# Dropping tied entries at a nucleus threshold: one replacing pass over the tile in place of a running count

**Profiler page.** The page is one execution under the profiler, slowest core; times in us unless marked ns, Lnnn a source line. Parts: engine busy times, 40 slices in busy tenths (PEclk is TensorE's granted clock), DMA queues, the critical chain, the costliest instruction groups (busy, mean ns, idle before and its releaser), DMA issues.

```text
span 2093.1 us, 27167 instructions
## 1 busy us (share of the span) xinstructions
PE 1674.2 (80%) x8358; PEld 1260.7 (60%) x8476; DVE 1850.1 (88%) x4393; ACT 1420.7 (68%) x1619; POOL 1295.5 (62%) x2395
## 2 busy tenths in 40 slices
PE   2649999959999999999554958945999599999991
PEld 1317777747777777777322746733776477777770
DVE  4869999999999999995648999999999999999967
ACT  2657777748888888883647847844887488887821
POOL 0266566526666666661248867888788888888812
PEclk9869999979999999999966989977999799999995
DMA  4005555525555555555101212211222232222232
GB/s 131 1 1 169 166 172 176 177 93 175 174 175 176 176 176 177 171 169 174 50 1 35 90 46 86 86 52 35 86 86 86 74 94 86 86 86 87 86 109 62
DMA packets 172895, 227.11 MB, mean 109 GB/s; under 512 B 6544, under 2 KB 163664, under 8 KB 168592
## 3 DMA queue, kind: packets, MB, share of 16 engines
q1 hardware_dynamic: 168080, 157.75, 24.4%
q10 hardware_dynamic: 4608, 67.11, 8.8%
HBM read 214.48 MB, written 10.35 MB: 107 GB/s over the span
## 4 chain that ended last, share of the span: by engine, by line
DVE 54%; POOL 20%; issue 10%; PE 8%; ACT 4%; DMA 2%; DVEq 0%; SPq 0%; POOLq 0%; ACTq 0%
DVE small L1023 10%; DVE below L1018 9%; DVE bufs L1153 7%; DVE bufs L981 7%; POOL g L810 3%; DVE small L1037 3%; DVE window L1035 3%; POOL g L812 2%; PE ps_logits L404 2%; PE ps_turn L417 2%; PE ps_adj L441 2%; POOL top_of L856 2%; PE ps_att L428 1%; DVE probs_t L949 1%; DVE below L1105 1%
## 5 line engine op out<-in xcount | busy, mean ns | idle before, releaser
L599 ACT ACTIVATE probs_t<-ps_turn 128x512 f32<-128x512 f32 x512 | 287.8, 596 | 321.7 <-PE ps_turn L417 305.5
L417 PE MATMUL ps_turn<-eye_sb,bufs 128*128 128x128 f32 x2048 | 320.4, 298 | 213.5 <-DVE bufs L1153 165.3
L428 PE MATMUL ps_att<-probs_t,xa 128*128 128x256 f32 x2048 | 452.2, 379 | 2.7 <-ACT probs_t L599 2.7
L428 PEld LDWEIGHTS ps_att<-probs_t,xa 128*128 128x128 f32 x2048 | 388.8, 190 | 61.5 <-ACT probs_t L599 3.7
L417 PEld LDWEIGHTS ps_turn<-eye_sb,bufs 128*128 128x128 f32 x2048 | 231.8, 148 | 308.0 <-DVE bufs L1153 184.2
L1023 DVE MAX8 small<-below 128x8 f32<-128x256 f32 x1056 | 351.5, 411 | 2.2
L1018 DVE SCALAR_TENSOR_TENSOR below<-bufs,top_of 128x4096 f32<-128x4096 f32 x66 | 296.3, 4490 | 44.4 <-POOLq L857 30.3
L981 DVE TENSOR_SCALAR_CACHE_REDUCE bufs<-ps_logits 128x1024 f32<-128x1024 f32 x256 | 302.4, 1212 | 21.4 <-PE ps_logits L404 20.7
L1153 DVE SCALAR_TENSOR_TENSOR bufs<-bufs,tests 128x4096 f32<-128x4096 f32 x64 | 286.7, 4480 | 6.0 <-DVE bad_any L1009 6.0
L567 ACT ACTIVATE bufs<-bufs,neg_max 128x2048 f32<-128x2048 f32 x128 | 254.6, 1993 | 33.7 <-DVE neg_max L987 33.7
L810 POOL TENSOR_SCALAR g<-raw,g,point 128x1 f32<-128x1 f32 x64 | 121.7, 1902 | 201.6 <-ACT point L582 190.2
(11 more groups left out here) (247 smaller groups left out, 2609.2 us busy)
## 6 DMA issues: line engine op xcount, KB each, us to landing
adj_buf<-adj_t SPq DMA_DIRECT2D x256, 512.0 KB, 4.7
xf<-adj ACTq DMA_DIRECT2D x32, 2048.0 KB, 8.0
z_sum<-z_pair SPq DMA_DIRECT2D x31, 128.0 KB, 1.9
xa_next<-fin SPq DMA_DIRECT2D x16, 128.0 KB, 2.2
xf_next<-fin SPq DMA_DIRECT2D x16, 128.0 KB, 2.0
fin<-z_sum SPq DMA_DIRECT2D x16, 128.0 KB, 2.3
out<-xf SPq DMA_DIRECT2D x1, 1920.0 KB, 8.3
u_eye<-u_t SPq DMA_DIRECT2D x2, 64.0 KB, 2.1
```

The lines of the kernel that those rows point to most:

```text
L417: mm = pe.transpose(ps_turn[:, f % 2, j * P:(j + 1) * P], bufs[:, buf, blk * P:(blk + 1) * P], eye_sb[:])
L428: mm = pe.matmul(ps_att[:, 0:2 * P], xa[:, j, :], probs_t[:, j, :], start=(j == 0), stop=(j == NT - 1))
L599: act.activation(probs_t[:, 4 * f:4 * f + 4, par * P:(par + 1) * P], ps_turn[:, f % 2, :].rearrange("p (j i) -> p j i", i=P), ACT.Copy).th ...
```

**Old kernel.**

- time, median of 3: 2093.89 us (2093.73 to 2094.11)
- profiled execution, its own time: 2094.93 us
- its span: 2093.1 us
- granted TensorE clock, mean: 0.921 of full speed
- PE / PEld busy: 80% / 60% of the span
- DVE busy: 1850.1 us, 88%
- ACT busy: 1420.7 us, 68%
- POOL busy: 1295.5 us, 62%
- chain of waits, by engine: DVE 54%, POOL 20%, issue 10%, PE 8%, ACT 4%, DMA 2%

**Reference program.**

```python
def _top_p_attention(X, W1, W2, W3):
    q = X @ W1.T @ W2.T
    k = X @ W3.T
    probs = jax.nn.softmax(q @ k.T / TAU, axis=-1)
    idx = jnp.argsort(-probs, axis=-1)
    sp = jnp.take_along_axis(probs, idx, axis=-1)
    cs = jnp.cumsum(sp, axis=-1)
    keep_sorted = cs - sp < TOP_P                    # TOP_P = 0.9
    ...
    mask = jnp.zeros(probs.shape, dtype=bool).at[rows, idx].set(keep_sorted)
    A = probs * mask
    return A / jnp.maximum(A.sum(-1, keepdims=True), 1e-12)

h = relu(layernorm(x));  Xf = Xa = h;  R = row_normalised(adj + eye)
for n in range(2):
    A = _top_p_attention(Xa, W1, W2, W3)
    Xf = R @ Xf
    Xa = A @ Xa
    Z = Z + Xf @ U1[n].T + Xa @ U2[n].T
out = x + layernorm(h + Z) * ln_g + ln_b
```

**Change tried.** A missed window and a tied threshold now give one grade per row (`bad`): 4 for a missed window, 2 for a row in which more than eight tied entries are to be kept, otherwise 0. One `all_bad` brings it to a register, and the separate one for the tie flag is gone. In every tile that entered the branch, `drop_few_ties` now runs without a test of its own: up to eight copies of the threshold, as many as the row keeps, are replaced by 4.0 in a copy of the tile, and one pass keeps what is above the threshold or was replaced. The running count stays for rows of grade 2. Eight small constants are written at the start.

```diff
+        eight = sb("eight", [P, 8])
+        share = sb("share", [P, 4])
+        tied_list = sb("tied_list", [P, 8])
...
             link(dve.memset(bad[:], 0.0))
+            for i in range(8):
+                link(dve.memset(eight[:, i:i + 1], float(i)))
...
-            def window_failed():
-
-                link(dve.tensor_reduce(bad[:, 0:1], flags[:, 0:3], AX.X, ALU.max))
+            missed, ratio, many, under = (share[:, i:i + 1] for i in range(4))
+            MISSED = 0x40800000
+            MANY = 0x40000000
+
+            def grade():
+
+                link(dve.tensor_reduce(missed, flags[:, 0:3], AX.X, ALU.max))
                 link(dve.tensor_scalar(cut, cut_test, 1.0, None, mul))
                 link(dve.scalar_tensor_tensor(out=window_tmp[:], in0=window[:], scalar=cut, in1=window[:], op0=is_gt,
                                               op1=mul, accum_out=over))
+                portion()
+
+            def portion():
+
+                link(dve.reciprocal(up, cut))
+                link(dve.tensor_scalar(ratio, lack, over, up, sub, mul))
+                link(dve.tensor_scalar(ratio, ratio, 0.5, None, ALU.max))
+                link(dve.tensor_scalar(many, ratio, 8.0, 2.0, is_gt, mul))
+                link(dve.scalar_tensor_tensor(out=bad[:, 0:1], in0=missed, scalar=4.0, in1=many, op0=mul, op1=ALU.max))
...
-            def drop_ties(e):
-
-                link(dve.reciprocal(up, cut))
-                link(dve.tensor_scalar(gate, lack, over, up, sub, mul))
-                link(dve.tensor_scalar(gate, gate, 0.5, 1.0, ALU.max, add))
+            def drop_ties_in_order(e):
+
+                link(dve.tensor_scalar(gate, ratio, 1.0, None, add))
                 link(dve.tensor_scalar(below[:], e, cut, None, ALU.is_equal))
                 link(dve.tensor_tensor_scan(below[:], below[:], below[:], 0.0, add, ALU.max))
                 link(dve.scalar_tensor_tensor(out=below[:], in0=below[:], scalar=gate, in1=e, op0=is_ge, op1=mul))
                 link(dve.scalar_tensor_tensor(out=e, in0=below[:], scalar=cut, in1=e, op0=ALU.not_equal, op1=mul))
+
+            def drop_few_ties(e):
+
+                link(dve.tensor_scalar(tied_list[:], eight[:], ratio, cut, is_lt, mul))
+                link(dve.tensor_scalar(under, many, -0.25, 1.0, mul, add))
+                link(dve.tensor_tensor(under, under, cut, mul))
+                link(dve.match_replace(below[:], tied_list[:], e, 4.0))
+                link(dve.scalar_tensor_tensor(out=e, in0=below[:], scalar=under, in1=e, op0=is_gt, op1=mul))
...
                 failed = all_bad(lambda: take_two(2))
                 with dve.If(failed > 0):
                     restart()
-                    window_failed()
-                    not_whole = all_bad()
-                    with dve.If(not_whole > 0):
+                    grade()
+                    worst = all_bad()
+                    with dve.If(worst >= MISSED):
                         restart()
                         move_top(par)
                         window_cut(e, par)
-                        window_failed()
-                        failed_again = all_bad()
-                        with dve.If(failed_again > 0):
+                        grade()
+                        again = all_bad()
+                        with dve.If(again >= MISSED):
                             restart()
                             general_cut(e, par)
-                            link(dve.memset(b2, 1.0))
+                            link(dve.memset(missed, 0.0))
+                            portion()
+                            all_bad()
                         dve.end_ifs()
                     dve.end_ifs()
                     restart()
-                    link(dve.tensor_scalar(bad[:, 0:1], b2, 1.0, None, mul))
-                    tied = all_bad()
-                    with dve.If(tied > 0):
+                    crowd = dve.value_load(bad_any[0:1, 5:6].bitcast(I32))
+                    with dve.If(crowd >= MANY):
                         restart()
-                        drop_ties(e)
+                        drop_ties_in_order(e)
                     dve.end_ifs()
+                    restart()
+                    drop_few_ties(e)
                 dve.end_ifs()
```

More of the change, by code:

```diff
@@ L1074, in move_top @@
                 link(dve.tensor_tensor(lowered, lowered, raised, add))
-                link(dve.tensor_scalar(keep, bad[:, 0:1], 0.5, top, is_lt, mul))
-                link(dve.tensor_scalar(mid, bad[:, 0:1], 0.5, lowered, is_gt, mul))
+                link(dve.tensor_scalar(keep, missed, 0.5, top, is_lt, mul))
+                link(dve.tensor_scalar(mid, missed, 0.5, lowered, is_gt, mul))
                 link(dve.tensor_tensor(top, keep, mid, add))
```

**Effect.** The kernel needs nearly the same time, 0.25% less.

The changed kernel takes 2088.63 us (median of 8, 2087.48 to 2090.23) against 2094.0 us before; the ratio is 0.9975, with a 95% interval of 0.9964 to 0.9986. It is faster by 5.4 us where 12 were forecast; the time lies in the upper part of the forecast range of 2074 to 2092.

A forecast was written before the change was run, and what follows sets the result against it. The prediction took VectorE, 54% of the chain of waits, as the bound where the change acts. Terms of -33, +21 and +1 us summed to -11 to -12 us, giving 2082 us, likely between 2074 and 2092.

The forecast's parts named there:

- The cost of the replacement: VectorE, entered tiles: replacing over 4096 elements takes about 4.5 us; at 8.8 us, about 2103 us total; slower given 0.11.
- Three tied tiles: Branch in three tied tiles: 9.0 us of new passes replace 20.0, 11.0 less each, 33 us less together.
- The fear that GpSimd's guesses would hide part of it: After two of three tied tiles the chain leaves VectorE for GpSimd, 20% of the chain; time then nearer 2090 us.
- Two missed tiles: Branch in two missed tiles without ties: replacing passes now run too, 10.6 us more each, 21 us more together.
- the sum itself: Whole kernel: -33 us tied tiles, +21 us missed tiles, +1 us constants, giving -11 to -12 us.
- the eight constants written at the start: Start of the kernel: writing eight constants adds about 1 us.

**Why the prediction was right in its terms and wrong in its sum.**

The change was faster, as forecast, by 5.4 us instead of 12. The main cause of the gain: three tied tiles drop from 51.5 to 40.3 us each, 33.8 us together. The main cause of its small size has two parts, one foreseen and one not: two tiles whose window had missed but which have no ties grow by 10.9 us each, 21.7 us together, and jumps over the longer branch stall VectorE by 4.3 us in tiles that never enter it. Another 2.2 us went in small pieces outside the five tiles.

**The cost of the replacement.** It was seen only at 128 elements (0.275 us) and put at 4.5 us for 4096, with 8.8 as the bound that would have made the kernel slower. It takes 4.41 us, 1.08 ns an element: the rate of the pass behind it (4.48 us, 1.09 ns) was the right guide.

**Three tied tiles, forecast at 11.0 us less each.** Measured 11.3, and the later tiles did not take it back. The fear that GpSimd's guesses would hide part of it, which would have left 2090 us, came near the time by luck and for a wrong reason: the offset of the later masking passes keeps each of the three steps.

**Two missed tiles, forecast at 10.6 us more each.** Measured 10.9 and 10.8. With the pass put under a test for ties they came out 9.8 and 9.4 us shorter, so the unconditional pass was a real cost on the path.

**The step that failed is the sum itself**, "-33 + 21 + 1" for the three tied tiles, the two missed ones and the eight constants written at the start: it counted the instructions that run and gave the 59 tiles that jump over the branch no term at all. The jump grew from 119 to 138 listed VectorE instructions, and the first instruction behind it came about 1 us late in four of those tiles, the same four in both profiles. With the same executed work and the never-run bodies left out, so that the jump is 104 instructions, the stalls vanish and the kernel takes 2082.85 us, 5.1 us less than the changed kernel and 10.3 less than the kernel before timed beside it: most of the forecast gain is back. In the opposite direction, 19 never-run instructions added to the old kernel made it 9.6 us slower, and 150 made it 89 us slower. The fetches can be seen: queue 14, of kind instruction, moved 1.15 MB before, 1.23 after, 1.23 with the 19 instructions, 1.69 with the 150, 1.09 without the never-run bodies. Their times show what the late instruction waits for. Ahead of each of the four, a packet of 8 KB starts 1.86 to 1.89 us before the instruction does; of the 49 other jumps in the changed kernel that have a maximum behind them, one has a packet 1.7 to 2.3 us ahead. In all the kernels together 86 such stalls were traced ahead of the maximum, and each has its packet 1.7 to 2.3 us ahead.

The trace thus shows a late first instruction behind a longer jump, and a fetch of instructions at each of them. The Trainium skill, "Runtime: NRT & Kernel Launch", section "Instruction fetch mechanics", has a rule for it: instructions are brought ahead in sequence, and a taken branch whose target is not in the window already fetched waits for a fetch. The runs agree: no stall with a jump of 88 or 104 instructions, one with 119, four with 138, and one at every jump that has a maximum behind it with 269. The page gives no time for such a wait; here most are 0.95 to 1.5 us.

**What stays open.** The same listed jump of 138 gave four stalls in the changed kernel and twelve in the padded old one, so length alone does not set which tiles stall. In the padded kernel they stand three or six tiles apart within a step, which points to where each jump falls in the fetched code; that was not tried. Of the 6.5 us lost outside the five tiles, 2.2 are not stalls behind the branch; 1.1 of them lie between the steps, where two profiles of the same kernel also differ by 0.5 us.

**What to carry to other kernels.**

Code in an unrolled loop that is almost never run is not free: count its instructions, and look at the first instruction behind the jump for idle time that nothing else ends. Here a jump over 104 listed instructions cost nothing, and one over 138 cost 4.3 us in one kernel and about 10 in another, so rare fallbacks are kept short or out of line, and a change to them is priced in the tiles that skip them too. A pass made unconditional for a few tiles is priced by which of these tiles needed it before.

**What the runs showed of the hardware that was not expected.**

Replacing up to eight values of a row is one pass at the rate of the masking pass: 4.41 us for 128x4096 float32 against 4.48, after 0.09 us to load the values; the running count over the same tile took 8.69 us.

Bringing a value into a register and testing it leaves VectorE idle, and two in a row more so. From the reduction's end to the next arithmetic VectorE waits 0.6 us after one load and a test that falls through, and 1.3 to 1.6 us in the changed kernel's entered tiles, where a second load and test and a jump come behind it.

The stalls seen are what is left of a longer wait. In most tiles two takes of logits, 1.2 us each, are queued between the reduction and the jump and run while the register is loaded and the jump is made. In the last three tiles of a step nothing is queued there, and the masking pass follows the jump directly. Its first such row in the old kernel:
```profile
923.60 4.49 DVE L1153 SCALAR_TENSOR_TENSOR bufs<-bufs,tests 128x4096 f32<-128x4096 f32 x1 [1.02 <-DVE bad_any L1009]
```
and with 150 never-run instructions in the branch:
```profile
971.90 4.48 DVE L1155 SCALAR_TENSOR_TENSOR bufs<-bufs,tests 128x4096 f32<-128x4096 f32 x1 [4.13 <-remote]
```
There the longer jump costs 3.1 us more, and 2.2 to 3.1 in the six tiles where nothing covers it, against 1.2 us on average in the 53 others.

On GpSimd, an operation on 128x1 elements lasts about as long as the large arithmetic pass of VectorE that it falls in: in the old kernel's trace all 133 such passes beside which GpSimd worked have an operation of over 1.5 us beside them, where most take 0.2 to 0.6. Beside the last running count of the old kernel (8.69 us), from GpSimd's timeline:
```profile
1623.22 8.72 POOL L830 TENSOR_SCALAR g<-g 128x1 f32<-128x1 f32 x1
```
The replacing pass is an exception. In the changed kernel GpSimd worked beside three of the five, and had nine operations of 0.2 to 0.6 us in or across each. The last one, with two of the nine:
```profile
1627.30 4.41 DVE L1130 MATCH_REPLACE8 below<-tied_list,bufs 128x4096 f32<-128x4096 f32 x1
...
1627.51 0.24 POOL L832 TENSOR_SCALAR g<-g 128x1 f32<-128x1 f32 x1
...
1628.41 0.30 POOL L836 TENSOR_SCALAR g<-g 128x1 f32<-128x1 f32 x1
```
GpSimd's busy time fell from 1295.5 to 1224.8 us with the same 2395 instructions. That the tied tiles' gain was kept because GpSimd was freed fits this but was not tried.
